# Attention in fp32 on one Trainium2 core: the joining of two half-row maxima moves from VectorE to ScalarE, and a fifteenth key tile moves from TensorE's transposes to VectorE's

## The chip, the cores and the metric

The kernel runs on 1 core of one Trainium2 chip. The metric is the time of one execution in device microseconds. Here it is 3157.94 us, the median of 3 runs (3156.8 to 3158.17).

## What is computed

One transformer layer on an input of 2 batches of 2048 tokens of width 256, all in fp32: the input, plus multi-head attention of its layer norm (16 heads of width 64), plus a mixture of 32 experts (the best 8 of each token, at most 512 tokens an expert) with a shared expert, also of the layer norm. What matters here is the attention:

```python
Q = jnp.einsum('btd,hkd->bthk', x, W_Q) + b_Q
K = jnp.einsum('btd,hkd->bthk', x, W_K) + b_K
V = jnp.einsum('btd,hkd->bthk', x, W_V) + b_V
scores = jnp.einsum('bqhk,bshk->bhqs', Q, K) / jnp.sqrt(jnp.asarray(d_head, x.dtype))
attn = jax.nn.softmax(scores, axis=-1)
out_h = jnp.einsum('bhqs,bshk->bqhk', attn, V)
return jnp.einsum('bqhk,hdk->bqd', out_h, W_O) + b_O
```

`d_head` is 64, so the scores are divided by 8.

## The kernel before

It has three stages, one after the other. `project_and_route` makes the layer norm, q, k and v, the router and the shared expert; `run_experts` computes the 32 experts; `attend` does the attention and adds everything up. The change touches the first and the third.

**Projection.** TensorE multiplies the transposed layer norm by 128 columns of `wq` or `wk` at a time (`qk`, L523). ScalarE adds the bias and rounds to a high part, and GpSimd or VectorE computes the low part; both go to HBM as `q_parts` and `k_parts`. The first of these products waits for the weights and for `score_done`, the router's scores (L521, L522). VectorE meanwhile adds `bo` to the input (L374) and then begins the routing with L378.

**Attention.** The work is cut into 32 heads (2 batches of 16), and a head into 16 slots, one for each query tile of 128 rows (`slots`, L853). Each engine runs its own list of the same slots, in an order written out by hand, and semaphores tie them together. In slot s of a head:

- TensorE (`body`, L1162) transposes the last key tiles of query tile s-2 (`transpose`, L1115), computes the 2048 scores of tile s in two halves of 1024 (`score`, L1094, eight matmuls on L1110), projects a finished tile (`project`, L1147), and multiplies four key tiles of an earlier group by v (`times_v`, L1127). Four slots form a group, whose 16 key tiles are spread over four `places`; place 0 has the last four key tiles, in the order `FIRST_TILES`.
- VectorE (`body`, L1260) takes the maximum of the early and of the late half (`maximum`, L1235), joins them to the negated and scaled row maximum `neg_max` (L1244), and transposes the 32x32 blocks of the first `MOVED` = 14 key tiles of tile s-1 (`turn_blocks`, L1248).
- ScalarE (`body`, L1208) scales a projected tile (`scale_out`, L1198), computes the exponential of the late half (`exponent`, L1184, half 1), copies what TensorE has transposed to SBUF (`take`, L1177) and computes the exponential of the early half. The late exponential waits for `max_done`. In some slots it also copies the v product (L1221), and after slots 6, 10 and 14 it scales two, three and three gathered expert rows (L1228).
- After each group SyncE sends the off-diagonal 32x32 blocks of the moved tiles across partitions, in 12 transfers (`exchange`, L928, issued on L934), and GpSimd copies the diagonal ones (`diagonal`, L1047). SyncE's one queue also carries the loads of q, k, v and `wo` for the slots ahead.

So a full transpose of a key tile is made in one of two ways. 14 tiles take VectorE's block transpose and the exchange by DMA into `moved`. The other two, `TURNED`, take TensorE's transpose into PSUM and ScalarE's copy into `turned_sb`. In place 0 TensorE first multiplies the two turned tiles, then waits for the exchange of its group (L1137 to L1139), and goes on with two moved ones.

The waits on which the text rests are these. TensorE computes the late scores of a tile once the late exponential of the tile before has freed their PSUM banks (L1105), and the early scores once the early exponential of two tiles before has (L1102). The late maximum comes after the late scores (L1237), and the first block transpose of a group waits for the exchange of two groups before (L1254).

## Time and profile before

| | |
|---|---|
| median of 3 runs | 3157.94 us (3156.8 to 3158.17) |
| span of the profiled execution | 3342.4 us |
| start of attention's scores | near 965 us of the span |
| TensorE, matmuls busy | 3124.5 us, 93% of the span |
| VectorE busy | 2625.2 us, 79% |
| ScalarE busy | 1965.3 us, 59% |
| GpSimd busy | 2101.7 us, 63% |
| DMA, mean | 205 GB/s |

The profile is of one execution, whose time the page gives as its span; that span is 184 us over the median of the unprofiled runs. Times inside the profile are microseconds from the start of the span. PE is TensorE's matmuls and PEld its weight loads, DVE is VectorE, ACT ScalarE, POOL GpSimd, SP SyncE, and a q behind a name is its sequencer. A busy time includes what overlaps the next instruction, so two neighbours can sum to more than the distance of their starts.

### The profile page before, as it was taken

What the parts mean: (1) busy time and instruction counts of PE and PEld (TensorE: products, weight loads), DVE (VectorE), ACT (ScalarE), POOL (GpSimd) and SP (SyncE); (2) the same over time, 40 slices, a digit from 0 to 9 for tenths busy, and PEclk for the clock granted to TensorE, in tenths of its full rate; (3) what the DMA queues carried; (4) which work ended last, traced back from release to release, by engine and by line L of the source; (5) the groups of instructions that cost most, each with busy time, mean ns of one, the idle gap of its engine ahead of it and who ended that gap; (6) DMA issues with size and microseconds to landing.
All of it is one profiled execution on the core that took longest, in us unless ns stands there. A gap on an engine that the chain in (4) does not pass through costs nothing.

```text
span 3342.4 us, 53910 instructions
## 1 busy us (share of the span) xinstructions
PE 3124.5 (93%) x13443; PEld 1609.9 (48%) x13444; DVE 2625.2 (79%) x2773; ACT 1965.3 (59%) x3797; POOL 2101.7 (63%) x2148
## 2 busy tenths in 40 slices
PE   7965659999979999999999999999999999999998
PEld 3433323445544555555555555455555555555554
DVE  8600013433359999999999999999999999999995
ACT  4500003203447777777777777677777777777775
POOL 4877771001126777777777777667777777777776
PEclk9987769999989999999999999999999999999999
DMA  8810017776658988879899888898888889888987
GB/s 315 326 66 23 17 42 283 252 178 209 229 155 227 227 226 215 220 202 222 225 223 225 215 217 204 210 253 221 225 220 217 214 209 221 225 223 218 219 204 182
DMA packets 318996, 685.52 MB, mean 205 GB/s; under 512 B 120749, under 2 KB 170680, under 8 KB 318544
## 3 DMA queue, kind: packets, MB, share of 16 engines
q1 hardware_dynamic: 289744, 626.48, 71.1%
q0 software_dynamic: 29184, 58.22, 5.4%
q8 instruction: 32, 0.52, 0.1%
q14 instruction: 36, 0.29, 0.0%
HBM read 198.37 MB, written 159.51 MB: 107 GB/s over the span
## 4 chain that ended last, share of the span: by engine, by line
PE 64%; DMA 2%; SPq 1%; DVE 1%; issue 1%; POOL 1%; ACT 0%; POOLq 0%; ACTq 0%
PE at_ps L1110 26%; PE at_ps L1142 25%; PE at_ps L1157 8%; PE at_ps L1123 5%; DMA at_moved<-at_blocks 1%; SPq L934 1%; DVE at_half_max L1239 1%; DVE at_blocks L1256 1%; DMA out<-ahead_acc 0%; POOL at_moved L1052 0%; POOL ahead_acc L1067 0%; ACT at_prob L1193 0%; DMA ahead_acc<-base 0%; SPq L783 0%; POOL ahead_acc L1044 0%
## 5 line engine op out<-in xcount | busy, mean ns | idle before, releaser
L1193 ACT ACTIVATE at_prob<-at_ps,at_neg_max 128x1024 f32<-128x1024 f32 x1024 | 1150.4, 1123 | 323.7 <-DVE at_neg_max L1244 284.5
L1239 DVE TENSOR_REDUCE at_half_max<-at_ps 128x1 f32<-128x1024 f32 x1024 | 1202.2, 1215 | 26.6 <-PE at_ps L1110 25.2
L1256 DVE STREAM_TRANSPOSE at_blocks<-at_prob 128x1792 f32<-128x1792 f32 x512 | 1043.1, 2037 | 5.9 <-DMA at_moved<-at_blocks 3.2
L1052 POOL COPY at_moved<-at_blocks 32x1792 f32<-32x1792 f32 x512 | 858.2, 1676 | 159.2 <-DVE at_blocks L1256 61.0
L1110 PE MATMUL at_ps<-ahead_k_hl,ahead_q_hh 128*128 128x512 f32 x2048 | 854.1, 417 | 22.9 <-ACT at_prob L1193 16.2
L1142 PE MATMUL at_ps<-at_moved,at_v 128*64 128x512 f32 x3584 | 863.2, 595 | 6.9 <-DMA at_moved<-at_blocks 6.9
L1110 PE MATMUL at_ps<-ahead_k_hl,ahead_q_ll 128*128 128x512 f32 x2048 | 809.4, 395 | 0.0
L1067 POOL TENSOR_TENSOR ahead_acc<-ahead_acc,at_scaled 128x256 f32<-128x256 f32 x512 | 376.5, 735 | 228.0 <-ACT at_scaled L1205 105.6
L1110 PEld LDWEIGHTS at_ps<-ahead_k_hl,ahead_q_hh 128*128 128x128 f32 x2048 | 388.6, 190 | 96.9 <-ACT at_prob L1193 24.2
L1142 PEld LDWEIGHTS at_ps<-at_moved,at_v 128*64 128x64 f32 x3584 | 262.5, 138 | 354.5 <-issue 299.6
L1205 ACT ACTIVATE at_scaled<-at_ps,at_inv 128x256 f32<-128x256 f32 x512 | 242.9, 474 | 316.2 <-PE at_ps L1157 263.0
L1110 PEld LDWEIGHTS at_ps<-ahead_k_hl,ahead_q_ll 128*128 128x128 f32 x2048 | 389.3, 190 | 68.1
L1157 PE MATMUL at_ps<-ahead_dn,ahead_xe 128*64 128x256 f32 x2048 | 334.6, 405 | 3.7 <-ACT at_scaled L1205 2.4
L289 POOL DMA_INDIRECT xbuf<-pr_ebase,pr_stage_i x256 | 249.9, 976 | 100.2 <-issue 73.8
L1123 PEld LDWEIGHTS at_ps<-keep_ident,at_prob 128*128 128x128 f32 x1024 | 104.3, 141 | 413.7 <-issue 364.9
L648 POOL DMA_DIRECT2D ye<-ahead_acc x32 | 24.3, 758 | 424.2 <-ACT ahead_acc L665 421.0
L1123 PE MATMUL at_ps<-keep_ident,at_prob 128*128 128x128 f32 x1024 | 225.2, 302 | 1.2 <-ACT at_scaled L1205 1.2
L1193 ACT ACTIVATION_READ_ACCUMULATOR at_prob<-at_ps,at_neg_max 128x1 f32 x1024 | 204.8, 200 | 0.0
L1157 PEld LDWEIGHTS at_ps<-ahead_dn,ahead_xe 128*64 128x64 f32 x2048 | 102.7, 135 | 189.7 <-issue 185.5
L337 ACT ACTIVATE pr_score<-pr_ps 128x512 f32<-128x512 f32 x32 | 19.1, 597 | 296.3 <-remote 239.4
L1181 ACT COPY at_turned_sb<-at_ps 128x256 f32<-128x256 f32 x512 | 186.7, 365 | 9.1 <-PE at_ps L1123 9.1
L539 PE MATMUL pr_ps<-pr_xnT,pr_wg 128*128 (+1 forms) x128 | 79.9, 749 | 110.1 <-DVE pr_tables L439 72.8
(112 smaller groups left out, 2783.7 us busy)
## 6 DMA issues: line engine op xcount, KB each, us to landing
at_moved<-at_blocks SPq DMA_DIRECT2D x1536, 224.0 KB
ahead_k_hl<-k_parts SPq DMA_DIRECT2D x64, 512.0 KB, 8.2
ahead_q_hh<-q_parts SPq DMA_DIRECT2D x128, 256.0 KB, 4.3
ahead_q_ll<-q_parts SPq DMA_DIRECT2D x128, 256.0 KB, 6.1
xbuf<-pr_zeros SPq DMA_DIRECT2D x32, 512.0 KB, 3.9
q_parts<-pr_part_hi SPq DMA_DIRECT2D x64, 256.0 KB
q_parts<-pr_part_lo SPq DMA_DIRECT2D x64, 256.0 KB
k_parts<-pr_part_hi SPq DMA_DIRECT2D x64, 256.0 KB
```

The lines of the kernel that those rows point to most:

```text
L289: nc.gpsimd.indirect_dma_start(out=scr["xbuf"][:, :], out_offset=bass.IndirectOffsetOnAxis(ap=stage_i[:, q, k:k + 1], axis=0), in_=stage_x ...
L1052: nc.gpsimd.tensor_copy(moved[r * 32:(r + 1) * 32, parity, r, :, :, :], blocks[r * 32:(r + 1) * 32, parity, r, :, :, :]).then_inc(diag_don ...
L1067: nc.gpsimd.tensor_tensor(acc[:, t, :], acc[:, t, :], scaled_sb[:, t % RING, :], ALU.add).then_inc(added, 1)
L1110: last = nc.tensor.matmul(ps[:, bank, :], q[:, g % 2, j * P:(j + 1) * P], k_hl[:, side, c * CH:(c + 1) * CH], start=first, stop=not first)
L1123: last = nc.tensor.transpose(ps[:, TURN_BANK, j * P:(j + 1) * P], prob[:, s["s"] % 2, t * P:(t + 1) * P], keep["ident"][:, :])
L1142: last = nc.tensor.matmul(ps[side:side + DH, PV_BANK, :], v[:, t, :], p_T, start=(place == 0 and n < 2), stop=(place == GT - 1 and n >= le ...
L1157: last = nc.tensor.matmul(ps[side:side + DH, TURN_BANK, 0:D], oT[:, g % 2, j * P + side:j * P + side + DH], wo[:, s["out_side"], :], start ...
L1181: nc.scalar.copy(turned_sb[:, parity, :, :, j, :], ps[:, TURN_BANK, 0:TURNED * P].rearrange("p (t r c) -> p t r c", r=QD, c=32)).then_inc( ...
L1193: nc.scalar.activation(prob[:, i % 2, half * 1024:(half + 1) * 1024], ps[:, banks[0]:banks[1], :].rearrange("p b c -> p (b c)"), ACT.Exp, ...
L1205: nc.scalar.activation(scaled_sb[:, t % RING, :], ps[:, TURN_BANK, 0:D], ACT.Identity, scale=inv[:, t:t + 1]).then_inc(scaled, 1)
L1239: nc.vector.tensor_reduce(half_max[:, i % 2, half:half + 1], ps[:, banks[0]:banks[1], :], AX.XY, ALU.max).then_inc(max_step, 1)
L1256: nc.vector.transpose(blocks[:, parity, :, j, :, :].rearrange("p c t k -> p t c k"), prob[:, (s["s"] - 1) % 2, 0:MOVED * P].rearrange("p ( ...
```

## The change

Four things are done at once.

- `MOVED` goes from 14 to 15: VectorE transposes 15 key tiles, TensorE one. `FIRST_TILES` begins with tile 15, the one that stays turned, and the wait for the exchange in place 0 stands ahead of the second product instead of the third.
- The maxima of the two halves are written negated. VectorE's joining operation goes, with its wait for the early exponential of the tile before.
- ScalarE joins them: `rise` is relu(`neg_early` - `neg_late`), with `neg_early` as the bias operand, and `neg_max` is `neg_early` - `rise`, the smaller of the two negated halves. The second operation waits for the first, the exponential for the second.
- The division by 8 leaves the exponential's scale. `wq` and `bq` are multiplied by 1/8 on VectorE ahead of the addition of `bo`, and the first product of q waits for it.

```diff
@@ project_and_route
             dve.wait_ge(weights_loaded, N_WEIGHTS * 16)
+            nc.vector.tensor_scalar(wq[:, :, :], wq[:, :, :], DH ** -0.5, None, ALU.mult)
+            nc.vector.tensor_scalar(bq[:, :], bq[:, :], DH ** -0.5, None, ALU.mult).then_inc(q_scaled, 1)
             link(nc.vector.tensor_tensor(x_sb[:, :, :], x_sb[:, :, :],
...
             pe.wait_ge(weights_loaded, N_WEIGHTS * 16)
+            pe.wait_ge(q_scaled, 1)
             pe.wait_ge(score_done, 2)
@@ tables
-MOVED = 14
+MOVED = 15
-FIRST_TILES = (14, 15, 13, 12)
+FIRST_TILES = (15, 14, 13, 12)
@@ attend, TensorE
                 for n, t in enumerate(tiles):
-                    if place == 0 and n == 2:
+                    if place == 0 and n == TURNED:
                         pe.wait_ge(diag_done, QD * (group + 1))
                         pe.wait_ge(exchanged[parity], exchanges(s["head"] - (1 if s["s"] < PV_LAG else 0), g))
@@ attend, ScalarE
                 if half == 1:
+                    neg_early, neg_late = neg_half[:, i % 2, 0:1], neg_half[:, i % 2, 1:2]
+                    act.wait_ge(half_done, 2 * tile + 2)
+                    nc.scalar.activation(rise[:, i % 2:i % 2 + 1], neg_late, ACT.Relu, bias=neg_early, scale=-1.0
+                                         ).then_inc(rise_done, 1)
+                    act.wait_ge(rise_done, tile + 1)
+                    nc.scalar.activation(neg_max[:, i % 2:i % 2 + 1], rise[:, i % 2:i % 2 + 1], ACT.Identity,
+                                         bias=neg_early, scale=-1.0).then_inc(max_done, 1)
                     act.wait_ge(max_done, tile + 1)
...
-                                     ACT.Exp, bias=neg_max[:, i % 2:i % 2 + 1], scale=DH ** -0.5,
+                                     ACT.Exp, bias=neg_max[:, i % 2:i % 2 + 1],
@@ attend, VectorE
-                nc.vector.tensor_reduce(half_max[:, i % 2, half:half + 1], ps[:, banks[0]:banks[1], :],
-                                        AX.XY, ALU.max).then_inc(max_step, 1)
-                if half == 1:
-                    dve.wait_ge(max_step, 2 * tile + 2)
-                    wait_pos(dve, early_exp, tile - 1)
-                    nc.vector.tensor_scalar(neg_max[:, i % 2:i % 2 + 1], half_max[:, i % 2, 0:1],
-                                            half_max[:, i % 2, 1:2], -(DH ** -0.5), ALU.max, ALU.mult
-                                            ).then_inc(max_done, 1)
+                nc.vector.tensor_reduce(neg_half[:, i % 2, half:half + 1], ps[:, banks[0]:banks[1], :],
+                                        AX.XY, ALU.max, negate=True).then_inc(half_done, 1)
```

What this makes of the engines' lists is seen at two places. First, ScalarE in a slot of the head loop, from the scaling of a projected tile to the early exponential (ISA and REGISTER_ALU rows prepare the values that semaphores are compared with). Before:

```order
L1205 ACTIVATE at_scaled<-at_ps,at_inv 128x256 [waits at_added]
L1188 REGISTER_ALU [waits at_blocks_done]
L1193 ACTIVATE at_prob,at_half_sum<-at_ps,at_neg_max 128x1024 [waits at_turned,at_max_done]
L1181 COPY at_turned_sb<-at_ps 128x8x32 [waits at_pv_done,at_turned]
L1193 ACTIVATE at_prob,at_half_sum<-at_ps,at_neg_max 128x1024 [waits at_blocks_done]
```

and with the change:

```order
L1218 ACTIVATE at_scaled<-at_ps,at_inv 128x256 [waits at_added]
L1195 ISA [waits at_blocks_done]
L1196 ACTIVATE at_rise<-at_neg_half 128x1 [waits at_half_done]
L1198 REGISTER_ALU
L1199 ACTIVATE at_neg_max<-at_rise,at_neg_half 128x1 [waits at_rise_done]
L1206 ACTIVATE at_prob,at_half_sum<-at_ps,at_neg_max 128x1024 [waits at_turned,at_max_done]
L1187 COPY at_turned_sb<-at_ps 128x4x32 [waits at_pv_done,at_turned]
L1206 ACTIVATE at_prob,at_half_sum<-at_ps,at_neg_max 128x1024 [waits at_blocks_done]
```

Two operations of one element a partition stand ahead of the late exponential, each waiting for what comes before it, and the copy of the turned tiles is half as wide.

Second, TensorE at place 0 of a group and the start of the slot behind it. Before:

```order
L1142 MATMUL at_ps<-at_turned_sb,at_v 64x512 [waits at_v_loaded0,at_oT_done]
L1142 MATMUL at_ps<-at_turned_sb,at_v 64x512
L1139 ISA [waits at_diag_done]
L1142 MATMUL at_ps<-at_moved,at_v 64x512 [waits at_exchanged0]
L1142 MATMUL at_ps<-at_moved,at_v 64x512
L34 ISA [waits at_copied,at_late_exp]
L1123 MATMUL at_ps<-keep_ident,at_prob 128x128 [waits at_scaled]
L1123 MATMUL at_ps<-keep_ident,at_prob 128x128
L1110 MATMUL at_ps<-ahead_k_hl,ahead_q_hh 128x512 [waits at_early_exp]
```

and with the change:

```order
L1148 MATMUL at_ps<-at_turned_sb,at_v 64x512 [waits at_v_loaded0,at_oT_done]
L1145 ISA [waits at_diag_done]
L1148 MATMUL at_ps<-at_moved,at_v 64x512 [waits at_exchanged0]
L1148 MATMUL at_ps<-at_moved,at_v 64x512 x2
L34 ISA [waits at_copied,at_late_exp]
L1129 MATMUL at_ps<-keep_ident,at_prob 128x128 [waits at_scaled]
L1116 MATMUL at_ps<-ahead_k_hl,ahead_q_hh 128x512 [waits at_early_exp]
```

One product instead of two stands ahead of the wait for the exchange, and one transpose of two is gone. The number of v products stays the same.

## Rows read from the trace of the kernel before

**Rows 1.** The page: its head, and the chain that ended last, by engine.

```profile
span 3342.4 us, 53910 instructions
...
PE 64%; DMA 2%; SPq 1%; DVE 1%; issue 1%; POOL 1%; ACT 0%; POOLq 0%; ACTq 0%
```

**Rows 2.** Busy time by stretch, one head; then PEclk, DMA share, GB/s.

```profile
1672.57:1745.14 72.57, 72.57 (x355) 37.75 (x354) 71.86 (x69) 53.75 (x109) 53.85 (x55) 1.00 0.88 219
```

**Rows 3.** The chain in order of time, one slot: start, us, what.

```profile
1722.44 0.58 PE at_ps L1157 x4
1723.02 1.72 PE at_ps L1142 x8
1724.73 0.37 PE at_ps L1123 x2
1725.11 1.85 PE at_ps L1110 x8
```

**Rows 4.** Groups of instructions: names, shapes, count | busy us, mean ns | idle before.

```profile
L1193 ACT ACTIVATE at_prob<-at_ps,at_neg_max 128x1024 f32<-128x1024 f32 x1024 | 1150.4, 1123 | 323.7 <-DVE at_neg_max L1244 284.5
L1239 DVE TENSOR_REDUCE at_half_max<-at_ps 128x1 f32<-128x1024 f32 x1024 | 1202.2, 1215 | 26.6 <-PE at_ps L1110 25.2
L1205 ACT ACTIVATE at_scaled<-at_ps,at_inv 128x256 f32<-128x256 f32 x512 | 242.9, 474 | 316.2 <-PE at_ps L1157 263.0
...
L1228 ACT ACTIVATE ahead_gu<-ahead_gu,at_g_gain 128x256 f32<-128x256 f32 x128 | 58.2, 512 | 0.0
```

**Rows 5.** Timeline of TensorE in the expert stage: start, us, instruction.

```profile
757.28 1.04 PE L718 MATMUL ex_ps<-keep_ident,ahead_xe 128*128 128x128 f32 x8
```

**Rows 6.** Timeline of VectorE in slots 2 and 3 of a head.

```profile
1703.54 2.32 DVE L1239 TENSOR_REDUCE at_half_max<-at_ps 128x1 f32<-128x1024 f32 x2
...
1706.02 2.03 DVE L1256 STREAM_TRANSPOSE at_blocks<-at_prob 128x1792 f32<-128x1792 f32 x1
1707.98 2.35 DVE L1239 TENSOR_REDUCE at_half_max<-at_ps 128x1 f32<-128x1024 f32 x2
```

**Rows 7.** Timeline of a slot: late maxima, late exponential, next late scores.

```profile
2002.79 2.36 DVE L1239 TENSOR_REDUCE at_half_max<-at_ps 128x1 f32<-128x1024 f32 x2
...
2005.43 1.12 ACT L1193 ACTIVATE at_prob<-at_ps,at_neg_max 128x1024 f32<-128x1024 f32 x1 [0.57 <-DVE at_neg_max L1244]
...
2006.44 0.19 ACT L1193 ACTIVATION_READ_ACCUMULATOR at_prob<-at_ps,at_neg_max 128x1 f32 x1
...
2007.11 0.39 PE L1110 MATMUL at_ps<-ahead_k_hl,ahead_q_hh 128*128 128x512 f32 x1
```

**Rows 8.** Timeline where TensorE stood waiting for the late exponential.

```profile
2116.26 0.19 ACT L1193 ACTIVATION_READ_ACCUMULATOR at_prob<-at_ps,at_neg_max 128x1 f32 x1
...
2116.51 0.80 PE L1110 MATMUL at_ps<-ahead_k_hl,ahead_q_hh 128*128 128x512 f32 x1 [3.56 <-ACT at_prob L1193]
```

**Rows 9.** Timeline of ScalarE after the three gain operations of slot 10.

```profile
1746.09 0.47 ACT L1205 ACTIVATE at_scaled<-at_ps,at_inv 128x256 f32<-128x256 f32 x1
1746.95 1.12 ACT L1193 ACTIVATE at_prob<-at_ps,at_neg_max 128x1024 f32<-128x1024 f32 x1 [0.39 <-DVE at_neg_max L1244]
```

**Rows 10.** SyncE's timeline at a head's second exchange; the stretch, as in rows 2.

```profile
1737.01 8.49 SPq L934 DMA_DIRECT2D at_moved<-at_blocks  x12
...
1737.00:1753.40 16.40, 16.40 (x82) 8.64 (x79) 16.22 (x17) 12.35 (x26) 12.60 (x12) 1.00 1.01 243
```

**Rows 11.** Timeline of TensorE, place 0 of that group (slot 13).

```profile
1754.63 1.06 PE L1142 MATMUL at_ps<-at_turned_sb,at_v 128*64 128x512 f32 x4
1755.50 1.06 PE L1142 MATMUL at_ps<-at_moved,at_v 128*64 128x512 f32 x4
```

**Rows 12.** Timeline of TensorE, slot 13 of a later head.

```profile
2047.10 1.08 PE L1142 MATMUL at_ps<-at_moved,at_v 128*64 128x512 f32 x4 [1.11 <-DMA at_moved<-at_blocks]
```

**Rows 13.** Timelines of VectorE and TensorE in the first stage.

```profile
39.76 8.69 DVE L374 TENSOR_TENSOR pr_x<-pr_x,pr_bo 128x8192 f32<-128x8192 f32 x1
...
48.70 1.95 PE L528 MATMUL pr_ps<-pr_xnT,pr_wq 128*128 128x512 f32 x4 [0.77 <-ACT pr_score L317]
```

7 lines of the change are left out of this document (5 added, 2 removed).

## The prediction

> **What bounds the kernel now.** I read the page first: the chain of waits is TensorE for 64% of the span [rows 1]. Almost all of that is attention: 32 heads of 16 slots (a slot is one query tile). So I cut out one steady head with the stretch view: 72.57 us, 4.54 us a slot, TensorE busy 72.57 and VectorE 71.86 of it, DMA share 0.88 [rows 2]. The chain inside a slot shows no wait: 0.58 projection, 1.72 times v, 0.37 two transposes, 1.85 scores, together 4.52 [rows 3]. TensorE binds, at 4.52, and the granted clock is 1.00 there.
>
> Then I asked how far behind the others are, since a change that takes 0.1 us from TensorE is worth no more than the next engine allows.
>
> VectorE: where TensorE is ahead, just after a head's start, its own round from first maximum to first maximum is 1707.98 - 1703.54 = 4.44 [rows 6]. It is 0.08 behind, no more.
>
> The loop through ScalarE: the late maxima end at 2002.79 + 2.36 = 2005.15, the exponential of the late half starts at 2005.43 and is released at 2006.44 + 0.19 = 2006.63. TensorE's first score of the next late half, which waits for it, starts at 2007.11 [rows 7]. Where TensorE really stood waiting, it started 2116.51 - 2116.45 = 0.06 after the release [rows 8]. So this loop has 0.48 - 0.06 = 0.42 us of slack.
>
> DMA: in head 10 the second exchange is issued from 1737.01, and until 1753.40 the 16 engines are at share 1.01, so it had not landed before that [rows 10]. Slot 13 starts its two turned tiles at 1754.63 and its moved tiles at 1755.50 without idling [rows 11]. It had landed by then. One head was late: TensorE stood 1.11 us before the moved tiles [rows 12]. Only this exchange, the second of a head, runs on full queues; the slack is 0 to 2 us.
>
> **The change, part by part.** All per steady slot, then per head; 31 heads count, the first one lacking most of the pipeline.
>
> TensorE loses one of two transposes. Eight back to back with nothing else take 1.04, with one's 0.28 as the tail: (1.04 - 0.28) / 7 = 0.11 each [rows 5]. Bounds: 0.05, if half of it lies under the weight loads around it, and 0.37 / 2 = 0.185 by the chain [rows 3]. I take 0.11, measured without neighbours: TensorE alone would go to 4.41. The v product has the same 16 tiles, whether turned or moved.
>
> VectorE loses the small operation and gains a fifteenth of a transpose. Now the transpose starts 1706.02 - 1703.54 = 2.48 after the first maximum; the second maximum starts 2.32 - 1.21 = 1.11 after the first [rows 4, 6], and with nothing dependent on it the transpose can start another 1.11 on, at 2.22. From there it takes 1.96 now [rows 6], and 1.96 x 15/14 = 2.10 then. Its round is 4.32 instead of 4.44: behind TensorE's 4.41 still. Cost nothing, gain nothing; if TensorE went below 4.32 it would be the floor.
>
> ScalarE gains two 128x1 operations, each waiting for the one before. No 128x1 ACTIVATE is in the trace. From above: 256 elements from SBUF with a pointer operand take 0.51, and an element costs (1.123 - 0.474) / 768 = 0.00085, which leaves 0.51 - 0.22 = 0.29 [rows 4]. From below: the 128x1 read of the accumulator, 0.19 [rows 7]. From above 0.40 if fixed cost hides in both. I take 0.30, as the nearest row has the same operands. From the end of the maxima to the exponential is now 0.28 [rows 7]; then it is three handovers of 0.03 and two operations, 0.69. The exponential comes **0.41 later**. TensorE comes to the late half 0.11 earlier. The slack of 0.42 becomes 0.42 - 0.11 - 0.41 = -0.10. What is late there moves the early scores of the slot after, and those start the maxima whose exponential is late again: the loop spans two slots, 2 x 4.52 - 0.42 = 8.62 us now and 8.62 - 0.11 + 0.41 = 8.92 then, 4.46 a slot. That is over TensorE's own 4.41, and a gain of 0.06 a slot or **-0.96 a head**.
>
> ScalarE's load is no bound (53.75 of 72.57 [rows 2], and about 0.6 x 16 = 9.6 more), except after the two slots of a head with three gain operations. There the scaling of the projection starts at 1746.09 and takes 0.47, and only 0.39 is idle before the next exponential [rows 9]. It ends at 1746.56, then 0.41 later less the slot's 0.06, at 1746.91; the first small operation would want 1746.95 - 0.28 = 1746.67. That is 0.24 late, twice a head. One of the two falls just ahead of slot 13, where TensorE waits for the exchange anyway: **+0.24 a head**.
>
> The exchange carries 15 tiles: 12 transfers of 240 instead of 224 KB by the code's shapes, 0.197 MB more, at 243 GB/s 0.81 us later [rows 10]. The change also moves the wait: it stands before the second tile of the first v product, not the third, so it falls due at 1754.63, not 1755.50 [rows 11]. And the deadline moves with the pace: 4.5 slots x 0.06 = 0.27. Landing between 1754.2 and 1756.3 against 1754.36 gives a stall of 0 to 1.9. I take **+1.30 a head**, a bit over the middle, because the one late head shows a tail above [rows 12]. The other three exchanges have more room; I carry **+0.10** for them (0 to 0.3). Queued behind that wait are scores and transposes: everybody waits. GpSimd's copies grow by a fourteenth beside other work.
>
> The scaling of wq is 2048 elements a partition; the row ahead of it does 8192 in 8.69, so at most 2.2 us. It ends near 42, and TensorE's first q product starts at 48.70, released by the router scores [rows 13]. Cost 0; if the routing behind it on VectorE is not covered, up to 2.2 once. Dropping the exponential's scale costs nothing.
>
> Sum per head: -0.96 + 0.24 + 1.30 + 0.10 = +0.68. Times 31: **+21 us**, 3342.4 -> 3363 in the profiled execution. That execution's span is 184 us over the median of the runs, 3157.94; nothing in the head I read is idle, so I put the added microseconds on the median whole: **3179**.
>
> A measurement of this kernel can tell about 0.2%, 6 us, from no change.
>
> **Rivals.**
>
> A, the small operations are cheap (0.20 each, as the accumulator read [rows 7]). The exponential comes 0.21 later, the loop keeps 0.10 of slack, TensorE runs at 4.41: -1.74 a head. The stall grows with the pace to 1.0 + 4.5 x 0.11 = 1.5, others 0.15: about -0.1 a head, 3155. Against it: the 0.51 row. For it: a row's length may include what overlaps its neighbours. [...] Chance 0.18.
>
> B, **faster**: the later exchange does not reach TensorE. The place is slot 13; it decides once the landing, 0.81 later, is still ahead of 1754.36, that is if it lands before 1753.5 now. Then the stall goes and both ScalarE delays count: -0.96 + 0.48 = -0.48 a head, 3143. For it: head 10 idles nowhere now. Against it: the full queues up to 1753.40 [rows 10]. Chance 0.16.
>
> C, the transpose is worth the chain's 0.185 [rows 3]: TensorE alone 4.33, but the two-slot loop, (8.62 - 0.185 + 0.41) / 2, holds at 4.42; -1.60, stall 1.45, ScalarE 0.24, others 0.10: +0.19 a head, 3164. [...] The 0.11 of the back-to-back row contradicts it. Chance 0.06.
>
> D, the small operations cost 0.40 each: 0.61 later, the two-slot loop at (8.62 - 0.11 + 0.61) / 2 = 4.56, slower than now. +0.6 a head, ScalarE's delays 2 x 0.44, the exchange 0.4 on top: +1.9 a head, 3217. Against it: the row's 0.51 is for 256 elements. Chance 0.10.
>
> That the change doesn't do what it says has no place: the order shows 15 tiles, and no table load between the small operations and the exponential.
>
> **Numbers.** Forecast 0.50, A 0.18, B 0.16, C 0.06, D 0.10. Each 0.01 us of pace is 3.6 us (16 slots x 31, less what the stall takes back), each 0.1 us of stall 3 us. The stall's 0 to 1.9 alone makes the forecast's own range 3140 to 3200. Range 3132 to 3210: it takes in B and C and the near half of D; B with A's cheap operations, near 3104, and the far half of D stay out. Faster by over 0.2% are B, a quarter of A and a third of C: 0.23. Within 0.2% are half of A, most of the rest of C and a tenth of the forecast: 0.18. The rest is slower: 0.59.
>
> **What the profile after would show.** Two ScalarE groups of 512 at about 0.3 us each; the exponential 0.7 after the late maxima's end; TensorE idle before the late half's first score, released by ScalarE, in most slots; TensorE idle before moved tiles, about 1.3 us, once a head; a head of 73.2 us; the DMA share over 0.88. The forecast is wrong if the small rows are near 0.2 us, if slot 13 doesn't wait, or if VectorE's round is over 4.4.

## The result, and the profile after

| | before | after |
|---|---|---|
| median of the runs | 3158.06 us (3156.80 to 3158.32, 4 runs) | 3211.43 us (3210.22 to 3216.74, 4 runs) |
| ratio after / before | | 1.017, 95% interval 1.0155 to 1.0184 |
| span of the profiled execution | 3342.4 us | 3208.6 us |
| first maximum of attention to the end, in that execution | 2375.4 us | 2427.3 us |

The change costs 53 us. Forecast: 21 us (3179), with a range up to 3210. The direction was right, the size was not, and the median lies just outside the range.

The kernel before has its 184 us of extra span ahead of attention: the first maximum stands at 967.0 us there, at 781.3 in the profile after, and at 781.3 and 781.7 in the profiles of two versions further down (the tiles alone, and the kernel before with one copy moved) that leave q unscaled like the kernel before. So the scaling of q costs nothing here: its two rows on VectorE take 1.23 and 0.17 us and move no first maximum. From the first maximum to the end the traces differ by 51.9 us, so all of the loss is in attention.

Where in attention, by the starts of VectorE's first maximum of each head (L1239 before, L1252 after):

| stretch | before | after | difference |
|---|---|---|---|
| head 0 | 74.1 | 78.1 | +3.9 |
| heads 1 to 12 and 19 to 30 | 24 x 72.59 | 24 x 73.79 | +28.9 |
| heads 13 to 18 | 448.9 | 460.6 | +11.7 |
| from the last head's first maximum to the end | 110.3 | 117.6 | +7.3 |

Heads 13 to 18 lie around head 16, with which the second batch begins; in the kernel before, too, most of its long slots are there.

The page of the kernel after: its head, the engines of the chain that ended last, and the groups that answer to [rows 4] (busy us, mean ns | idle before, releaser).

```profile
span 3208.6 us, 52952 instructions
...
PE 3116.2 (97%) x12931; PEld 1547.7 (48%) x12932; DVE 2603.9 (81%) x2263; ACT 2201.6 (69%) x4821; POOL 2154.3 (67%) x2148
...
PE 69%; DMA 2%; SPq 1%; DVE 1%; ACT 1%; issue 1%; POOL 0%; ACTq 0%; POOLq 0%
...
L1252 DVE TENSOR_REDUCE at_neg_half<-at_ps 128x1 f32<-128x1024 f32 x1024 | 1207.6, 1219 | 117.0 <-PE at_ps L1116 112.4
L1206 ACT ACTIVATE at_prob<-at_ps,at_neg_max 128x1024 f32<-128x1024 f32 x1024 | 1149.3, 1122 | 16.6
...
L1116 PEld LDWEIGHTS at_ps<-ahead_k_hl,ahead_q_hh 128*128 128x128 f32 x2048 | 417.2, 204 | 196.5 <-ACT at_prob L1206 137.9
...
L1196 ACT ACTIVATE at_rise<-at_neg_half 128x1 f32<-128x1 f32 x512 | 151.4, 296 | 148.6 <-DVE at_neg_half L1252 137.2
```

The small operation takes 296 ns (forecast: 0.30 us). VectorE, which before idled 26.6 us ahead of its maxima [rows 4], now idles 117.0, and waits for TensorE. TensorE's weight load of the scores idles 196.5 us, 137.9 of them behind ScalarE's exponential. So the order of the engines has turned: TensorE waits for ScalarE, and VectorE for TensorE.

One head in the stretch view (columns as in [rows 2], where it was 72.57 us with TensorE busy throughout, ScalarE 53.75, DMA share 0.88):

```profile
1449.16:1522.70 73.54, 73.39 (x337) 36.20 (x338) 71.02 (x52) 61.03 (x141) 55.31 (x54) 1.00 0.90 227
```

TensorE looks busy here too, although it has 16 transposes fewer: matmul rows are drawn longer when a late weight load holds them (0.50 against 0.40 us in the rows of slot 5 below). Only the rows of the weight loads tell it.

VectorE's starts in slots 0 to 6 of that head (start, us, instruction [idle before, releaser]). This is the plainest view of the pace, as the first maximum starts once a slot:

```profile
1449.16 2.36 DVE L1252 TENSOR_REDUCE at_neg_half<-at_ps 128x1 f32<-128x1024 f32 x2 [0.17 <-PE at_ps L1116]
...
1453.72 2.35 DVE L1252 TENSOR_REDUCE at_neg_half<-at_ps 128x1 f32<-128x1024 f32 x2
...
1458.45 2.36 DVE L1252 TENSOR_REDUCE at_neg_half<-at_ps 128x1 f32<-128x1024 f32 x2 [0.29 <-PE at_ps L1116]
...
1462.87 2.35 DVE L1252 TENSOR_REDUCE at_neg_half<-at_ps 128x1 f32<-128x1024 f32 x2
...
1467.49 2.36 DVE L1252 TENSOR_REDUCE at_neg_half<-at_ps 128x1 f32<-128x1024 f32 x2 [0.19 <-PE at_ps L1116]
...
1471.92 2.35 DVE L1252 TENSOR_REDUCE at_neg_half<-at_ps 128x1 f32<-128x1024 f32 x2
...
1476.83 2.35 DVE L1252 TENSOR_REDUCE at_neg_half<-at_ps 128x1 f32<-128x1024 f32 x2 [0.47 <-PE at_ps L1116]
```

Slots 0 to 5 take 4.56, 4.73, 4.42, 4.62, 4.43 and 4.91 us. Taken over heads 1 to 11, the medians of all 16 are:

| slot | 0 | 1 | 2 | 3 | 4 | 5 | 6 | 7 | 8 | 9 | 10 | 11 | 12 | 13 | 14 | 15 |
|---|---|---|---|---|---|---|---|---|---|---|---|---|---|---|---|---|
| before | 4.62 | 4.56 | 4.44 | 4.51 | 4.54 | 4.53 | 4.52 | 4.52 | 4.54 | 4.66 | 4.52 | 4.52 | 4.54 | 4.53 | 4.51 | 4.52 |
| after | 4.56 | 4.74 | 4.41 | 4.61 | 4.42 | 4.93 | 4.41 | 4.61 | 4.42 | 5.08 | 4.41 | 4.62 | 4.56 | 4.82 | 4.41 | 4.61 |

Slots 1, 5, 9 and 13, in which TensorE begins a group's product with v (place 0), lost 1.29 us together. The other twelve together gained 0.25. My prediction had the same loop for all sixteen, and at slot 13 it looked for another reason, the exchange.

TensorE and ScalarE around the start of such a slot, number 5 of the same head: the late exponential's end, the late scores, the copy of the finished block (L1234, which the trace names ahead_xe; it is called the oT copy below, since it moves a group's finished v product from PSUM into `oT`, and TensorE may not begin the next group's product before it), the projection, and the first products with v.

```profile
1471.48 0.39 PE L1116 MATMUL at_ps<-ahead_k_hl,ahead_q_ll 128*128 128x512 f32 x1
1471.55 0.19 ACT L1206 ACTIVATION_READ_ACCUMULATOR at_prob<-at_ps,at_neg_max 128x1 f32 x1
...
1471.79 0.19 PEld L1116 LDWEIGHTS at_ps<-ahead_k_hl,ahead_q_hh 128*128 128x128 f32 x1 [0.35 <-ACT at_prob L1206]
1471.80 0.50 PE L1116 MATMUL at_ps<-ahead_k_hl,ahead_q_hh 128*128 128x512 f32 x1
...
1471.90 0.19 PEld L1116 LDWEIGHTS at_ps<-ahead_k_hl,ahead_q_ll 128*128 128x128 f32 x1
...
1472.14 0.40 PE L1116 MATMUL at_ps<-ahead_k_hl,ahead_q_ll 128*128 128x512 f32 x1
1472.14 0.19 PEld L1116 LDWEIGHTS at_ps<-ahead_k_hl,ahead_q_hh 128*128 128x128 f32 x1
1472.38 0.40 PE L1116 MATMUL at_ps<-ahead_k_hl,ahead_q_hh 128*128 128x512 f32 x1
...
1472.89 0.59 ACT L1234 COPY ahead_xe<-at_ps 128x512 f32<-128x512 f32 x1
...
1472.94 0.65 PE L1163 MATMUL at_ps<-ahead_dn,ahead_xe 128*64 128x256 f32 x4
...
1473.58 0.61 PE L1148 MATMUL at_ps<-at_turned_sb,at_v 128*64 128x512 f32 x1
...
1473.71 0.61 PE L1148 MATMUL at_ps<-at_moved,at_v 128*64 128x512 f32 x1
```

Three delays stand in it. First, the late half's weight load waits for the exponential: its matmul comes at 1471.80, 0.32 after the one ahead (1471.48), where the later ones come every 0.24 (1472.38 - 1472.14). And then there is a second price: the next matmul comes 0.34 later, at 1472.14. In these rows a load in step starts with the matmul ahead of its own (1472.14, for the matmul at 1472.38); the late one starts with its own matmul, and the one behind it only at 1471.90. So 0.09 of lateness costs 0.19, and the medians of slots 3, 7, 11 and 15 say 0.20. Second, the copy ends at 1472.89 + 0.59 = 1473.48, and the product with v starts at 1473.58, 0.64 after the projection instead of 0.48. Third, the moved tile starts 0.13 after the turned one; the two write the two halves of the output's partitions (0 to 63 and 64 to 127 by `side` in `times_v`, rows of 128*64; called the column halves below), and before they started within 0.01 of each other. The wait for the exchange stands between them now, but it is not enough by itself: with the same wait in the same place and the oT copy out of the way they start together again (the version with the early oT copy, below). So this delay, too, hangs on the late copy.

Medians over heads 1 to 11 and 20 to 29 for the place 0 slots, after less before: late half of the scores (first maximum to projection) +0.16, +0.23, +0.23, +0.07; projection to product with v +0.11, +0.17, +0.18, +0.18; product with v to the next transpose +0.09, +0.11, +0.11, +0.14; transpose and early scores -0.19, -0.12, -0.10, -0.11. The sums are 0.69, 0.64, 0.45 and -0.52 us a head, together 1.26.

### The profile page after: what moved, and what is told of

Its sections match the earlier page's. It is cut to its first block, busy times and chain, and to the rows that moved or that the text cites. A ratio compares the mean times of both kernels' runs of the same rounds, so it can differ in the third digit from the quotient of the medians.

```text
span 3208.6 us, 52952 instructions
## 1 busy us (share of the span) xinstructions
PE 3116.2 (97%) x12931; PEld 1547.7 (48%) x12932; DVE 2603.9 (81%) x2263; ACT 2201.6 (69%) x4821; POOL 2154.3 (67%) x2148
## 4 chain that ended last, share of the span: by engine, by line
PE 69%; DMA 2%; SPq 1%; DVE 1%; ACT 1%; issue 1%; POOL 0%; ACTq 0%; POOLq 0%
PE at_ps L1116 29%; PE at_ps L1148 27%; PE at_ps L1163 9%; PE at_ps L1129 4%; SPq L940 1%; DMA at_moved<-at_blocks 1%; DVE at_neg_half L1252 1%; ACT at_prob L1206 0%; DMA out<-ahead_acc 0%; DMA at_v<-v_rows 0%; DVE at_blocks L1263 0%; ACT at_rise L1196 0%; ACT at_neg_max L1199 0%; SPq L787 0%; ACT at_scaled L1218 0%
## 5 line engine op out<-in xcount | busy, mean ns | idle before, releaser
L1252 DVE TENSOR_REDUCE at_neg_half<-at_ps 128x1 f32<-128x1024 f32 x1024 | 1207.6, 1219 | 117.0 <-PE at_ps L1116 112.4
L1206 ACT ACTIVATE at_prob<-at_ps,at_neg_max 128x1024 f32<-128x1024 f32 x1024 | 1149.3, 1122 | 16.6
L1263 DVE STREAM_TRANSPOSE at_blocks<-at_prob 128x1920 f32<-128x1920 f32 x512 | 1110.1, 2168 | 10.4 <-DMA at_moved<-at_blocks 4.9
L1058 POOL COPY at_moved<-at_blocks 32x1920 f32<-32x1920 f32 x512 | 911.9, 1781 | 166.9 <-POOL at_total L1082 42.8
L1148 PE MATMUL at_ps<-at_moved,at_v 128*64 128x512 f32 x3840 | 976.9, 596 | 14.1 <-DMA at_moved<-at_blocks 9.3
L1116 PE MATMUL at_ps<-ahead_k_hl,ahead_q_hh 128*128 128x512 f32 x2048 | 888.4, 434 | 24.2 <-ACT at_prob L1206 17.5
L1116 PEld LDWEIGHTS at_ps<-ahead_k_hl,ahead_q_hh 128*128 128x128 f32 x2048 | 417.2, 204 | 196.5 <-ACT at_prob L1206 137.9
L1148 PEld LDWEIGHTS at_ps<-at_moved,at_v 128*64 128x64 f32 x3840 | 310.2, 137 | 347.8 <-issue 290.6
L1196 ACT ACTIVATE at_rise<-at_neg_half 128x1 f32<-128x1 f32 x512 | 151.4, 296 | 148.6 <-DVE at_neg_half L1252 137.2
L1038 POOL DMA_INDIRECT ahead_gu<-ye,at_g_index x128 | 132.4, 1034 | 77.3 <-POOL at_g_gain L1034 28.0
L1129 PE MATMUL at_ps<-keep_ident,at_prob 128*128 128x128 f32 x512 | 168.8, 330 | 2.6 <-ACT at_scaled L1218 2.6
L1038 POOL DMA_INDIRECT ahead_xe<-ye,at_g_index x128 | 131.0, 1023 | 58.8 <-issue 27.7
```

Of the source, the lines that this page charges most:

```text
L1038: nc.gpsimd.indirect_dma_start(out=row(k), out_offset=None, in_=scr["ye"][:, :], in_offset=bass.IndirectOffsetOnAxis(ap=g_index[:, k:k + 1 ...
L1058: nc.gpsimd.tensor_copy(moved[r * 32:(r + 1) * 32, parity, r, :, :, :], blocks[r * 32:(r + 1) * 32, parity, r, :, :, :]).then_inc(diag_don ...
L1116: last = nc.tensor.matmul(ps[:, bank, :], q[:, g % 2, j * P:(j + 1) * P], k_hl[:, side, c * CH:(c + 1) * CH], start=first, stop=not first)
L1129: last = nc.tensor.transpose(ps[:, TURN_BANK, j * P:(j + 1) * P], prob[:, s["s"] % 2, t * P:(t + 1) * P], keep["ident"][:, :])
L1148: last = nc.tensor.matmul(ps[side:side + DH, PV_BANK, :], v[:, t, :], p_T, start=(place == 0 and n < 2), stop=(place == GT - 1 and n >= le ...
L1206: nc.scalar.activation(prob[:, i % 2, half * 1024:(half + 1) * 1024], ps[:, banks[0]:banks[1], :].rearrange("p b c -> p (b c)"), ACT.Exp, ...
```

## The experiments

All edits are to the change unless it says otherwise. The time of a run stands beside the kernel before in the same comparison. Times of single slots are medians of heads 1 to 11.

### The tiles alone

Edit, to the kernel before:

```diff
-MOVED = 14
+MOVED = 15
...
-FIRST_TILES = (14, 15, 13, 12)
+FIRST_TILES = (15, 14, 13, 12)
...
-                    if place == 0 and n == 2:
+                    if place == 0 and n == TURNED:
```

> The kernel before with the tiles of the change alone: VectorE turns 15 key tiles and TensorE one, the join of the two maxima stays on VectorE. Theory of the late half (the change loses its time through ScalarE's 0.66 us between the late maximum and the late exponential, through the oT copy that it pushes back, and through the column halves of place 0 that no longer start together): here the first two are absent and the third is there (0.5 us a head, 16 us), but VectorE holds its join and 15 tiles, 4.57 us a score round, so a head of 16 scores takes about 73.3 us against 72.57: about 3190 us, from 3180 to 3200. If the fourth group's exchange were what costs (it carries 15 tiles here as in the change), the loss would be here in full: 3205 to 3215. If VectorE had slack, the time would be 3125 to 3145, one transpose less in each slot.

Measured: 3215.5 us against 3154.4, ratio 1.0187 (1.0173 to 1.0201). That is 15 us over my range, and at the edge of the rival's. VectorE in slots 3 and 4 of a head:

```profile
1465.07 2.32 DVE L1239 TENSOR_REDUCE at_half_max<-at_ps 128x1 f32<-128x1024 f32 x2
1467.42 0.21 DVE L1244 TENSOR_SCALAR at_neg_max<-at_half_max 128x1 f32<-128x1 f32 x1
1467.55 2.17 DVE L1256 STREAM_TRANSPOSE at_blocks<-at_prob 128x1920 f32<-128x1920 f32 x1
1469.64 0.14 DVE L1270 RECIPROCAL at_inv<-at_total 128x4 f32<-128x4 f32 x1
1469.70 2.32 DVE L1239 TENSOR_REDUCE at_half_max<-at_ps 128x1 f32<-128x1024 f32 x2
```

In these rows VectorE doesn't idle (ahead of its maxima in 1000 to 3100 us it does for 16.4 us in all), and eight slots take 4.57, as worked out; with the reciprocal 4.63, which I had left out. The steady head is 73.8 us, 0.5 more than expected. VectorE's round accounts for it (the reciprocal, and slots 0, 1 and 9 at 4.72, 4.70 and 4.68), and slot 13, where the rival had its loss, takes 4.63 like slots 4, 5, 8 and 12; so in the steady head it is not the exchange. Heads 13 to 18 are 463.3 us, worse than in the change, and the end, from the last head's first maximum on, is 116.5 us, 6.2 over before; there the rival may be at work. The staggered start is there (product with v to transpose 1.96 against 1.85) but costs nothing of its own, since VectorE sets the pace. The first maximum stands at 781.3 us, as in the change: scaling q through its weights costs nothing, as forecast.

### The join alone

```diff
-MOVED = 15
+MOVED = 14
...
-FIRST_TILES = (15, 14, 13, 12)
+FIRST_TILES = (14, 15, 13, 12)
```

> The change without its tiles: ScalarE joins, q is scaled, but VectorE turns 14 tiles and TensorE two, as before. Theory of the late half: the late exponential comes 0.41 us later, against a slack of 0.42 us in the odd slots: the late weight load costs up to 0.10 us in every other slot (0.8 us a head, 26 us at the most) and the oT copy 0.16 us four times a head (0.65 us a head, 20 us); column halves of place 0 start together as before (nothing there): about 3185 us, from 3175 to 3205. Rival, the exchange or the tiles cost, and the small operations are hidden: within 5 us of the kernel before, 3153 to 3163.

Measured: 3217.2 us against 3154.4, ratio 1.0197 (1.0182 to 1.0212). That is 63 us, more than the whole change, and 12 us over my range. Waits in 1000 to 3100 us (us in total, times, longest):

```profile
PEld at_ps L1116 <- ACT at_prob L1206: 74.2, 283, 2.7
PEld at_ps L1148 <- ACT ahead_xe L1234: 12.3, 26, 0.5
```

Its steady head is 74.48 us, 1.90 over before. The even slots stay at 4.52, the odd ones take 4.61 to 4.62 and the place 0 slots 4.75, 4.94, 5.08 and 4.79. From projection to product with v those take 0.67, 0.77, 0.91 and 0.72 against 0.51, 0.48, 0.60 and 0.48: 1.0 us a head for the oT copy, where I had expected 0.65, because the whole queue of ScalarE behind the join (late exponential, copy of the turned tiles, early exponential) comes 0.41 later and the oT copy is last in it. The first two products start together here, and still the place 0 slots are as long as in the change.

So the two parts don't add: 61 and 63 us alone, 53 together. Alone, each runs into a floor of its own (VectorE's 4.57; the late half and the oT copy on a slower TensorE). Together the tiles give back 0.70 a head of the join's 1.90.

### Three small operations instead of two

```diff
-                                         bias=neg_early, scale=-1.0).then_inc(max_done, 1)
+                                         bias=neg_early, scale=-1.0).then_inc(third_done, 1)
+                    act.wait_ge(third_done, tile + 1)
+                    nc.scalar.activation(third[:, i % 2:i % 2 + 1], neg_max[:, i % 2:i % 2 + 1], ACT.Identity
+                                         ).then_inc(max_done, 1)
...
-                                     ACT.Exp, bias=neg_max[:, i % 2:i % 2 + 1],
+                                     ACT.Exp, bias=third[:, i % 2:i % 2 + 1],
```

> The change with one small operation more on ScalarE (the joined maximum copied once more, 0.33 us, before the exponentials may read it). Theory of the late half: the late exponential starts 3.38 us after the early maximum against 3.05; every delay past TensorE's own pace of 4.41 us is then paid, half of it in each slot: two slots take about 9.35 us against 9.03 (2.5 us a head), and the oT copy comes another 0.33 us later four times (1.3 us a head at the most): 76.3 to 77.6 us a head, 3290 to 3335 us. Rival, ScalarE's small operations are hidden and the exchange costs: 3205 to 3220 us.

Measured: 3283.1 us against 3157.5, ratio 1.0395 (1.0378 to 1.0412). Two slots take 4.42 + 4.85 = 9.27 us (expected 9.35), a head 75.9. The late exponential costs nearly what the theory says: 0.33 us more of it make two slots 0.25 longer; of the oT copy's further delay little comes on top, since the late scores of the same slots are later too. The time lies 7 us under my range, far above what the rival allows.

### The oT copy ahead of the early exponential

```diff
+                if s["pv"] and s["pv"][2] == GT - 1:
+                    ...
+                    nc.scalar.copy(oT[:, g % 2, :].rearrange("p (j r c) -> p r j c", r=QD, c=32),
+                    ...
                 if s["scores"]:
                     exponent(s, 0)
-                if s["pv"] and s["pv"][2] == GT - 1:
-                    ...
```

> The change with one edit: ScalarE makes the copy of the finished block (0.59 us) ahead of the early exponential and not behind it, so that the first product with v of the next group need not wait for it. Theory of the late half: the wait of 0.13 to 0.20 us in slots 1, 5, 9 and 13 goes (0.65 us a head, 20 us): about 3190 us, from 3183 to 3198. Rival: the early exponential, 0.6 us later in one slot of four, then holds VectorE's transpose or TensorE's next early score, and the time stays at 3205 to 3215 or grows by 0.2 us four times a head to 3230.

Measured: 3216.6 us (3201.3 to 3223.0, 6 runs) against 3154.4, ratio 1.0198 (1.0183 to 1.0213). No gain; the time fits the rival. The profile is of the fastest of the six, 3201.3. Its slots say that the theory was half right: 1, 5 and 9 fell from 4.74, 4.93 and 5.08 to 4.44, 4.41 and 4.43, and slot 13 rose from 4.82 to 5.43. The other twelve got nearly 0.5 longer together, because the late weight loads now fall into the even slots, which take 4.60 to 4.62. Waits in 1000 to 3100 us, first of the change, then of this version:

```profile
PE at_ps L1148 <- DMA at_moved<-at_blocks: 4.8, 4, 2.4
```

```profile
PE at_ps L1148 <- DMA at_moved<-at_blocks: 12.7, 15, 2.8
...
ACT ahead_xe L1241 <- DMA ahead_xe<-ye,at_g_index: 6.3, 3, 3.1
```

The column halves start together again, with the satisfied wait still between them; from product with v to transpose slots 1, 5 and 9 take 1.82. In slot 5 of one head:

```profile
1179.60 0.59 PE L1148 MATMUL at_ps<-at_moved,at_v 128*64 128x512 f32 x1
...
1179.61 0.59 PE L1148 MATMUL at_ps<-at_turned_sb,at_v 128*64 128x512 f32 x1
```

The exchange that I had put at 1.30 us a head was hidden behind the oT copy. It shows as soon as the copy is out of the way. The diagonal blocks, for which TensorE waits in the same place, are no rival: GpSimd's last copy of that group ends over 4 us ahead of slot 13's first product in heads 1 to 12 and 19 to 27, and the exchange's last packet between 1.5 us ahead of it and 1.0 behind.

### The same edit on the join alone

> The join alone (14 tiles on VectorE) with the oT copy ahead of the early exponential. With the join alone the slots of place 0 lost 1.0 us a head between projection and product with v, the odd slots 0.8 us. The first goes: 73.4 to 73.6 us a head against 74.5, 3217 less 32: 3183 to 3190 us. Rival, the exchange of 14 tiles is as close behind as that of 15 was (slot 13 gave back 1.1 us there): 3200 us or more.

Measured: 3181.1 us against 3156.1, ratio 1.0079 (1.0062 to 1.0096), 2 us under my range and 36 us less than the join alone (each against the kernel before of its own comparison: 1.0197 to 1.0079). The slots of place 0 take 4.52, 4.53, 4.52 and 4.53; the head is 73.19 us, 0.3 below my figure, because these slots now fall into the short half of the alternation. The oT copy is shown: it was about two thirds of what the join costs (38 of 58.5 us from first maximum to end). What is left, 0.6 us a head, is the late weight loads: 4.52 and 4.61 in turn.

### The wait of place 0 ahead of both column halves

```diff
-                    if place == 0 and n == TURNED:
+                    if place == 0 and n == 0:
```

> The change with one edit: in place 0 TensorE waits for the exchange and the diagonal blocks ahead of the first product with v instead of ahead of the second, so that the two column halves start together again. Theory of the column halves: 0.11 to 0.14 us four times a head come back (0.5 us a head, 16 us): about 3195 us, from 3190 to 3202. Rival, the exchange is what TensorE waits for in slot 13 (it lands 0.08 us after the products start): the time stays, or grows by up to 0.1 us a head, 3209 to 3215.

Measured: 3209.4 us (3208.8 to 3211.9, 5 runs), ratio to before 1.0169 (1.0155 to 1.0183), against 1.0170 for the change: the same, where the rival had it. From product with v to transpose it is 1.87 again, but the product starts later in slots 1 and 9 (0.71, 0.66, 1.00 and 0.68 after the projection, against 0.62, 0.65, 0.78 and 0.66; medians of heads 1 to 11 and 20 to 29). So the stagger is worth 4.93 - 4.83 = 0.10 in slot 5, nothing in slot 1, and slot 9 loses 0.09. In slot 13 the exchange takes it back: with the wait one product earlier, TensorE's and its weight loads' waits for it in 1000 to 3100 us are 14.4 and 9.3 us instead of 4.8 and none. Why slot 9 loses is not shown.

### One small operation, and none

One operation: the sum of the two negated maxima, with q scaled by 1/128 and an exponential of scale 2. None: both exponentials take the early half's maximum. What they leave out stands in the expectations.

```diff
...
-                    nc.scalar.activation(rise[:, i % 2:i % 2 + 1], neg_late, ACT.Relu, bias=neg_early, scale=-1.0
-                                         ).then_inc(rise_done, 1)
-                    act.wait_ge(rise_done, tile + 1)
-                    nc.scalar.activation(neg_max[:, i % 2:i % 2 + 1], rise[:, i % 2:i % 2 + 1], ACT.Identity,
-                                         bias=neg_early, scale=-1.0).then_inc(max_done, 1)
+                    nc.scalar.activation(neg_max[:, i % 2:i % 2 + 1], neg_late, ACT.Identity, bias=neg_early
+                                         ).then_inc(max_done, 1)
...
```

> The change with the join in one ScalarE operation (the sum of the two negated half maxima, with q scaled so that this is their mean; and q is another eight times smaller, which leaves out the right temperature of the softmax). The late exponential starts 2.72 us after the early maximum instead of 3.05. Theory of the late half alone: no late weight load is left, the slots of a head take 4.41 to 4.44 us, the oT copy costs 0.1 us or nothing, the staggered halves stay: about 71.4 us a head, 3130 to 3145 us. Theory of the late half with the exchange behind it (as the last run with the early oT copy shows it: 1.1 us lost in slot 13 as soon as the other slots got shorter): the fourth group's exchange takes back 1.3 to 2 us a head: 72.5 to 73.4 us a head, 3165 to 3200 us.

> The change without the two small operations: both exponentials take the early half's maximum, VectorE still reduces both halves and the late exponential still waits for both (left out: the late half's part in the maximum, and q is another eight times smaller). The late exponential starts 2.40 us after the early maximum. Theory of the late half alone: as with one operation or 5 us less, since nothing waits for it any more: 3125 to 3145 us. With the exchange behind it: the same as with one operation within 8 us, because the exchange and not ScalarE sets the time there: 3160 to 3200 us.

Measured: 3247.9 us (ratio 1.0282, 1.0265 to 1.03) and 3250.1 us (1.0313, 1.0274 to 1.0353), both against 3157.5. Less work on ScalarE, and 36 us slower than the change. Neither theory had this sign. With one operation the slots are 4.64, 4.51, 4.41, 4.41, 4.42, 4.59, 4.41, 4.41, 4.42, 4.75, 4.41, 4.41, 4.42, then 5.65, 4.41 and 5.73. Ten run as fast as the theory of the late half says, and two, 13 and 15, give back more than that. Two places of the one-operation version, slot 13 (products with v and VectorE's transpose) and slot 15 (ScalarE's gain operations on gathered rows, GpSimd):

```profile
1516.22 1.90 PE L1146 MATMUL at_ps<-at_moved,at_v 128*64 128x512 f32 x6 [1.60 <-DMA at_moved<-at_blocks]
1516.27 2.18 DVE L1258 STREAM_TRANSPOSE at_blocks<-at_prob 128x1920 f32<-128x1920 f32 x1 [1.69 <-DMA at_moved<-at_blocks]
...
1526.26 1.31 ACT L1236 ACTIVATE ahead_xe<-ahead_xe,at_g_gain 128x256 f32<-128x256 f32 x3 [1.73 <-DMA ahead_xe<-ye,at_g_index]
1526.57 3.62 POOL L1056 COPY at_moved<-at_blocks 32x1920 f32<-32x1920 f32 x2 [3.40 <-DMA ahead_xe<-ye,at_g_index]
...
1527.97 0.14 PEld L1127 LDWEIGHTS at_ps<-keep_ident,at_prob 128*128 128x128 f32 x1 [1.92 <-ACT at_scaled L1213]
```

The transfers are late, and each one that is late stops an engine that everybody else waits for: the exchange stops TensorE (1.60 us here), a gathered row stops ScalarE (1.73 us), and behind its gain operation stands the next slot's exponential.

### The one-operation version with 14 tiles

> The version with one small operation, with 14 tiles on VectorE and two on TensorE: 0.77 MB a head less than with 15 in the exchange, and TensorE's pace is 4.52 us a slot. The DMA theory: the transfers fit again as they did before the change, so that this is faster than the same kernel with 15 tiles (3248 us) although each slot has one transpose more; the late exponential at 2.72 us is early enough, and only the oT copy costs 0.1 to 0.3 us four times: 72.7 to 73.3 us a head, 3158 to 3185 us. Without the DMA theory one transpose more in each slot would make it slower than 3248 us.

Measured: 3159.2 us against 3157.3, ratio 1.0006 (0.9996 to 1.0015). One transpose more in each slot, and 89 us faster than with 15 tiles, as the DMA theory had it. The head is 72.81 us. One engine floor higher (4.52 instead of 4.41) and one fifteenth less in the exchange, and TensorE waits for the exchange for 3.4 us in 1000 to 3100 us, where it was 17.7 with 15 tiles. By itself this run leaves a rival, since GpSimd's copies and VectorE's transposes are a fifteenth shorter too. The next section has the run that changes the transfers alone: with half of the exchange the one-operation version takes 2394.6 us from first maximum to end instead of 2464.0, so the transfers cost this version 69 us.

### Half of the exchange, in four kernels

```diff
-                        sp.dma_start(moved[c * 32:(c + 1) * 32, g % 2, r, :, :, :],
-                                     blocks[r * 32:(r + 1) * 32, g % 2, c, :, :, :]
+                        sp.dma_start(moved[c * 32:(c + 1) * 32, g % 2, r, 0:GT // 2, :, :],
+                                     blocks[r * 32:(r + 1) * 32, g % 2, c, 0:GT // 2, :, :]
...
+            nc.vector.memset(moved[:, :, :, :, :, :].rearrange("p a c g t k -> p (a c g t k)"), 0.0)
```

> The version with one small operation, and half of the exchange left out: each transfer carries two of its four query tiles, so 5.9 MB a head less (the other half of the turned tiles is set to zero once, by VectorE, ahead of the attention, which costs 8 to 16 us once). If the DMA queues are what made that version slower than the change (slots 13 and 15 of a head at 5.7 us while twelve others ran at 4.41), the stalls go: about 71.2 us a head, 3125 to 3150 us. If they came from anything else (ScalarE's order, the gathers' own latency), the heads stay at 74 to 75 us and the time at 3215 to 3260 us.

> The change with the same half of the exchange left out. If the change's own loss comes from ScalarE's two operations (late weight loads in every other slot, late oT copy) and the transfers only add the rough heads (13 to 18) and the uneven ones, a head stays at 73.6 us: 3195 to 3212 us with the zeroing. If the exchange of 15 tiles is what the change pays for, the heads fall to 72 us and below: 3130 to 3165 us.

> The kernel before with the same half of the exchange left out (and the same zeroing, 15 us). The change lost 16 us less from first score to end with half an exchange than with a whole one, after the zeroing is taken off 30 us. If the kernel before gives back as much for it, 3140 to 3146 us, the exchange is no part of the change's loss. If it gives back only what its rough heads 13 to 18 show (13 us) or less, 3156 to 3172 us, then the exchange is 15 to 30 us of the change's 53, and ScalarE's operations are the other 23 to 38.

> The change with the early oT copy and half of the exchange. With the whole exchange the early copy shortened slots 1, 5 and 9 by 0.3, 0.5 and 0.65 us and lengthened slot 13, and gained nothing. If it was the exchange that took it back, slot 13 is at 4.45 us now and a head takes 72.3 to 72.5 us: 3150 to 3162 us. Rival, another engine takes it back (GpSimd, whose additions held ScalarE in slots 0 and 1 in the one-operation version with half an exchange): 3170 to 3195 us.

| kernel with half an exchange | time | the same with all of it | steady head | heads 13 to 18 | first maximum to end |
|---|---|---|---|---|---|
| before | 3153.0 | 3156.1 | 72.58 | 436.4 | 2356.2 (whole: 2375.4) |
| the change | 3195.4 | 3211.4 | 73.60 | 445.3 | 2397.3 (whole: 2427.3) |
| early oT copy | 3201.9 | 3216.6 | 72.3, then 74 and over | 445.0 | 2404.3 |
| one operation | 3193.9 | 3247.9 | 71.5, then 74 and over | 441.3 | 2394.6 |

The first maximum is 12 to 17 us later in these for the zeroing. The slots of the change's undisturbed head don't care for the exchange: 73.60 with half of it, and the same slots to 0.03. With half an exchange, the change is 2397.3 - 2356.2 = 41.1 us over before; with a whole one 51.9. So **with the queues relieved 41.1 us of the loss stay, and 10.8 go**. The 41.1 are the engines' part: ScalarE's join, less what the fifteenth tile gives back on TensorE. The 10.8 are what fuller queues add; halving both exchanges also halves their difference, so they aren't the price of the size alone. Stretch by stretch, what the change has over before falls from 28.9 to 24.5 us in the 24 heads, from 11.7 to 8.9 in heads 13 to 18 and from 7.3 to 1.7 at the end, and rises from 3.9 to 5.9 in head 0. The change with half an exchange came in as expected (3195.4, from 3195); the kernel before (3153.0) fell between its two ranges: from first maximum to end it gives back 19.2 us, where the change gives back 30.0.

For the other two, the times miss every range: 3201.9 and 3193.9, where the DMA queues alone would have given 3150 to 3162 and 3125 to 3150. Slot 13 is at 4.41 with the early copy and 4.60 with one operation, and the heads that run smoothly are at 72.3 (heads 1 to 5 and 17 to 20 with the early copy) and 71.5 us, near what was worked out (72.3 to 72.5 and 71.2). But other heads take 74 to 76, with the loss in slots 0 and 1. There a third engine shows. Of the version with the early copy, two starts of ScalarE's scaling, and a wait over 1000 to 3100 us:

```profile
1462.12 0.47 ACT L1218 ACTIVATE at_scaled<-at_ps,at_inv 128x256 f32<-128x256 f32 x1 [2.17 <-POOL ahead_acc L1073]
...
1467.11 0.47 ACT L1218 ACTIVATE at_scaled<-at_ps,at_inv 128x256 f32<-128x256 f32 x1 [1.02 <-POOL ahead_acc L1073]
...
ACT at_scaled L1218 <- POOL ahead_acc L1073: 82.9, 56, 4.4
```

ScalarE may scale a projection only when GpSimd has added an earlier one: there are four buffers, but in slots 0 and 1 the code allows only two to be outstanding, and these are the slots that lose. GpSimd also copies the diagonal blocks (3.62 us for two with 15 tiles) and adds the gathered rows; from 1462.45 to 1473.10 its rows stand one behind the other with 0.3 us between most of them, and never over 1.0. In the change the same wait is there once, 0.8 us. That GpSimd is the floor here rests on these waits; no run lightened its work, and in this version it too waits for gathered rows (38.2 us in 1000 to 3100 us, 19 times). So what keeps these versions from TensorE's own pace are three things close together: the oT copy with the late weight loads, the full queues, and by its waits GpSimd.

### VectorE finds the joint maximum itself

```diff
...
-                nc.vector.tensor_reduce(neg_half[:, i % 2, half:half + 1], ps[:, banks[0]:banks[1], :],
-                                        AX.XY, ALU.max, negate=True).then_inc(half_done, 1)
+                if half == 0:
+                    nc.vector.tensor_reduce(low[:, i % 2, 0:1], ps[:, banks[0]:banks[1], :],
+                                            AX.XY, ALU.min).then_inc(half_done, 1)
+                else:
+                    ...
+                    nc.vector.memset(mark[:, :], 0.0)
+                    nc.vector.tensor_tensor_reduce(unused[:, :], ps[:, banks[0]:banks[1], :].rearrange("p b c -> p (b c)"),
+                                                   none[:, :].to_broadcast([P, 1024]), 1.0, low[:, i % 2, 0:1],
+                                                   ALU.add, ALU.min, low[:, i % 2, 1:2]).then_inc(max_done, 1)
```

> A version that needs no join: q is scaled by -1/8, the early half gives the minimum, and VectorE's second reduction starts from it (an element-wise operation with a running minimum), so that its result is the negated joint maximum; ScalarE has no small operation. If that operation takes as long as the reduction (1.22 us) VectorE's round is 4.50 to 4.57 us with the small operation that carries its wait: 72.5 to 73.5 us a head, 3155 to 3190 us. If it reads its two operands slower than the plain reduction, or its accumulator costs a second instruction, each 0.1 us more in it costs 1.6 us a head, 51 us in all.

Measured: 3247.5 us against 3157.5, ratio 1.0281 (1.0264 to 1.0298). Groups of VectorE in the trace of this version, 1000 to 3100 us (busy us, mean ns | idle before). L1247 is the early half's plain reduction. L1253 is the late half's operation with the running minimum, whose element-wise output `unused` is a bf16 tile in this version's code, and the read of its accumulator:

```profile
L1253 DVE CUSTOM_DVE_ANT_0 at_unused<-at_ps,at_none,at_low 128x1024 bf16<-128x1024 f32 x444 | 570.2, 1284 | 4.3 <-issue 4.3
L1247 DVE TENSOR_REDUCE at_low<-at_ps 128x1 f32<-128x1024 f32 x443 | 526.2, 1188 | 13.6 <-PE at_ps L1117 13.3
L1253 DVE DVE_READ_ACCUMULATOR2_ANT at_low<- 128x1 f32 x444 | 36.9, 83 | 0.0
L1252 DVE MEMSET at_mark<- 128x1 f32 x443 | 26.1, 59 | 56.6 <-DVE at_low L1247 5.8
```

1.284 + 0.083 us for the late half's reduction (L1253), where the plain one takes 1.188 in the same trace (L1247) and 1.219 in the change's; 0.06 for the operation that carries the wait, and 56.6 us of idle time ahead of that. VectorE's round is 4.66 us and the head 74.8, over the 72.5 to 73.5 expected. The surcharge that the expectation named came, and the idle time, which it didn't name, on top.

### The kernel before with the early oT copy

The same edit as above, to the kernel before.

> The kernel before with the oT copy ahead of the early exponential, the only piece found here that could beat both kernels. Slot 9 waits 0.12 us and slot 1 0.03 us for this copy in the kernel before: up to 0.2 us a head, 5 us: 3150 to 3156 us. Rival: the exchange, whose deadline comes earlier by the same 0.12 us, or the early exponential that it delays by 0.6 us, takes it back: no difference or slower, 3156 to 3175 us.

Measured: 3148.2 us (3144.2 to 3156.4, 6 runs) against 3157.3, ratio 0.9974 (0.9960 to 0.9988). It is faster than both kernels, and 2 us under my range. Slot 9 fell from 4.66 to 4.56, and two slots soon behind place 0 fell to VectorE's own round of 4.44 [rows 6]: slot 3 from 4.51 to 4.44 and slot 10 from 4.52 to 4.45. That makes a head of 72.3 us against 72.57. Over the 24 heads 1 to 12 and 19 to 30 the gain is 3.6 us, in heads 13 to 18 it is 5.9, which no expectation had. One head in the stretch view:

```profile
1434.61:1506.88 72.27, 72.27 (x353) 37.93 (x352) 71.58 (x70) 53.71 (x109) 53.78 (x55) 1.00 0.88 218
```

TensorE is busy throughout, VectorE 71.58 of 72.27. There is little left in this order of work.

## Why the prediction was wrong in size

**Right.** TensorE binds before, and a transpose less is 0.11 us: the undisturbed slots take 4.41, exactly TensorE's own pace of the prediction. The small operations take 296 ns each and the late exponential starts 3.05 us after the first maximum against 2.64, 0.41 later. VectorE's share: its transpose starts 2.27 us in and takes 2.17 (forecast 2.22 and 2.10). With the tiles alone it starts 2.48 in, takes as long, and the round is 4.57; less the difference that is about 4.36 here, an estimate, against the forecast's 4.32 and TensorE's 4.41. So it comes close to being the floor but isn't. The scaling of q is free. Rival A with its 0.20 us an operation fell: the rows show 0.296. Rival C's 0.185 a transpose fell with the 4.41.

**The two-slot loop, 8.92 us, mis-sized.** It measures 4.41 + 4.61 = 9.02. The lateness of 0.10 is as forecast, but a late weight load costs its lateness and 0.10 more for the matmul behind it. The delay behind the gain operations is there, and smaller: the late exponential of slots 11 and 15 starts 3.19 us after the first maximum instead of 3.05, 0.14 and not 0.24 late, and slots 12 and 0 take 4.56 instead of 4.42; but it is paid both times, 0.28 a head. For the twelve slots without place 0 the forecast had 12 x -0.06 + 0.24 = -0.48 a head; they gained 0.25.

**The oT copy, missing.** This is the step that failed. The prediction followed the delayed exponential to TensorE's late scores only, and put everything else that a later ScalarE does at nothing ("ScalarE's load is no bound"), but for the gain operations. Behind the late exponential on ScalarE are the copy of the turned tile, the early exponential, and in four slots a head the oT copy, and TensorE's first product with v waits for that. It costs 0.64 us a head from projection to product and, with the stagger that goes with it, 0.45 more from product to transpose; the four slots lost 1.29 together. In the join alone, 1.3 of the 1.9 us a head go with the early copy. It had no slack before. From the kernel before, slot 9 of head 10:

```profile
1735.69 0.59 ACT L1221 COPY ahead_xe<-at_ps 128x512 f32<-128x512 f32 x1
...
1735.91 0.65 PE L1157 MATMUL at_ps<-ahead_dn,ahead_xe 128*64 128x256 f32 x4
...
1736.51 1.08 PE L1142 MATMUL at_ps<-at_turned_sb,at_v 128*64 128x512 f32 x4
```

The product starts 0.60 after the projection, where slots without this wait have 0.48, and 0.23 after the copy's end. In slots 1, 5, 9 and 13 it started 0.05, 0.12, 0.24 and 0.12 after the copy before, and 0.05, 0.10, 0.24 and 0.10 in the change, where it waits every time.

**The exchange, +1.30 a head, wrong in place.** The sign that I had named came: slot 13 hardly waits for it. It takes 4.82 us, against 4.79 with half an exchange, and TensorE's waits for it are 4.8 us in all, four times, in 1000 to 3100 us. The four slots before its deadline got longer, not shorter as I had it, 18.24 to 18.67 us (slots 9 to 12 of the table above), so the deadline moved 0.43 us later, and from issue to the last packet the exchange took 17.3 us instead of 16.6 (medians of heads 1 to 11), near the 0.81 forecast. Nor is it the only exchange on full queues, as I had it: from 1753.47 to 1770.00 of the kernel before, with the third under way, the DMA share is 1.02 at 262 GB/s, and the third takes 16.5 us, 17.2 with the change. The traces with half an exchange put 10.8 us on the fuller queues in all: 5.6 at the end, 4.4 in the heads outside 13 to 18, where some are longer than 73.6, 2.8 in heads 13 to 18, and -2.0 in head 0. I had 1.30 x 31 = 40. One error hid the other: without the 40 us for the exchange my sum would have been a gain of 19. So it was luck that the direction came out right, with +1.30 and +0.10 for the exchange standing where the oT copy's 1.29 belonged.

**Head 0 and the last one.** I had counted 31 equal heads. Head 0 costs 3.9 us more, and that goes with the small operations: it takes 70.7 us with none, 73.4 with one, 78.1 with two and 83.1 with three, and 74.5 with the tiles alone. In its first 15 us TensorE is busy for 10.15 us against 10.50 before, and the mean granted clock is 0.61 of full speed against 0.83; how much of the head's loss is wait and how much clock is not separated. The end costs 7.3, of which 5.6 go with half an exchange.

**What the steady slots leave.** By the medians a head costs 1.04 us more, where the forecast had 0.68. That is about 11 of the 31 us by which the traces' 51.9 exceed the forecast. The rest is what 31 equal heads can't show: head 0, the end, heads 13 to 18 and the single longer heads.

**Rival D** gives 3217, near the time, from operations of 0.40 us, which is not what happened; a right number from a wrong cause.

Still open: what else is in the 7.3 us at the end (the tiles alone have 6.2 there and the join alone 5.1, so they don't add), and why heads 13 to 18 are worse in the tiles-alone version than in the change. Neither was tried. The version with 15 tiles whose GpSimd work is lightened was not tried either.

## What to carry to other kernels

When an instruction becomes later, list everything that is queued behind it on its own engine, down to the rarest, and ask of each who waits for it; the one that comes once in four rounds can cost more than the one that comes in each (here the four slots behind the oT copy lost 1.29 us a head, and the other twelve gained 0.25). When engines lie as close as here (rounds of 4.44 us on VectorE and 4.52 on TensorE [rows 3, 6]) and the queues are as full (DMA share 0.88 over a head, 1.01 over the second exchange [rows 2, 10]), an edit shows one of them, and taking work off the one that binds can make the kernel slower (here 36 us), because the transfers then miss deadlines; without half of the exchange 69 us came back. Before trading tiles between engines, try moving the instruction in the order of its queue: one block of code moved gave 9 us on the kernel before and 36 on the join alone, though nothing on the change, where the exchange stood right behind it.

## What the runs showed of the hardware

- In the change, a 128x1 ACTIVATE with a bias pointer from SBUF takes 296 ns (L1196, 512 of them) and 295 ns (L1199, 512); in slot 2 of the head above they start at 1460.84 and 1461.17, and the exponential that depends on the second at 1461.50: 0.33 us from start to start. The read of the accumulator, also 128x1, takes 0.20 there (1024 of them), so it is no measure for these ACTIVATEs.
- In slot 5 of the change, a weight load that waits 0.35 us for its release delays its matmul by 0.09 us and then holds the second one by another 0.10 (0.34 instead of 0.24 from first to second). In the join alone the first matmul of slots 3, 5, 7, 9, 11 and 15 isn't late (0.23 after the one ahead), and the second still comes 0.32 after it (medians of heads 1 to 11).
- In the kernel before and in the join alone, where nothing stands between the first two products of place 0, they start within 0.01 us of each other. In the change the wait for the exchange stands between them and the oT copy had held the first: they start 0.10 to 0.15 apart, and from product with v to transpose it is 1.96 to 1.99, where the kernel before has 1.85 to 1.87. With the early oT copy the same wait is between them and the first isn't held: in slots 1, 5 and 9 they start within 0.01, and it is 1.82.
- The transfers of the change's head above are 73.54 us x 227 GB/s = 16.7 MB. At that pace TensorE waits for the exchange for 4.8 us in 1000 to 3100 us. At the 71.5 us of the smooth heads with one operation and half an exchange, the same bytes would need 234 GB/s, an estimate from these two; the trace before shows 243 over the 16.4 us of the second exchange at share 1.01 [rows 10] and 262 over the third's 16.5 at 1.02. That is close, but no run shows what the queues can do at most. Slots 13 and 15 of the one-operation version take 1.05 and 1.3 us more than with half an exchange; heads 1 to 11 take 75.2 on the mean.
- In the version where VectorE finds the joint maximum, the element-wise operation with a running minimum takes 1.284 us and a separate read 0.083 us for 128x1024 from PSUM. The plain reduction of the same shape takes 1.188 us in that trace, 1.215 in the kernel before and 1.219 in the change.
